# A decoder layer on one core: a later output weight, reordered last steps, and output low halves ahead of the maxima

### What is the reference?

```python
x = _layernorm(x + attn(x))                  # cached keys and values, 32 heads of 128
# cross attention: 32 sequences of 64 queries and 64 keys, 32 heads on 8 key heads
q = (query @ Wq + bq).reshape(B, L, NKV, G, HDIM)
k_, v_ = jnp.split(kv @ Wkv + bkv, 2, axis=-1)
scores = jnp.einsum('blkgd,bmkd->bkglm', q, k) * scale
attn = jax.nn.softmax(scores, axis=-1)
o = jnp.einsum('bkglm,bmkd->blkgd', attn, v).reshape(B, L, NHEAD * HDIM)
x = _layernorm(x + o @ Wo + bo)
# feed forward
z = jnp.einsum('bsd,od->bso', x, W) + b
u = jnp.einsum('bsd,edr->ebsr', x, A)        # the low-rank product
m = jnp.einsum('ebsr,ero,e->bso', u, B, p_scores)
gamma = jnp.minimum(C_CLAMP * norm_z / (norm_m + EPS), 1.0)
x = _layernorm(x + z + gamma * m)
```

### What does the change do?

It has three parts. First, the fourth output weight of each group is loaded, and split by ScalarE and GpSimd, in step 1 of the group, behind the halves of the output on ScalarE, and no longer in step 0; its low half is computed on GpSimd, where VectorE did it. Second, on VectorE the low halves of the output come right behind the transpose of the scores, ahead of the maxima (in the last step, behind the sums). Third, in the last two steps TensorE does the transposes of the feed-forward tiles and the first feed-forward products ahead of the output projection, the second low-rank product goes between the last values and the last projection, and the other engines' orders and the PSUM banks follow that.

```diff
 def blocks_at(g, s):
     if s == 0:
-        return [("wo2", 4 * g + j) for j in range(4)]
+        return [("wo2", 4 * g + j) for j in range(3)]
...
+def late_block(g, s):
+
+    return [("wo2", 4 * g + 3)] if s == 1 else []
...
     for n in range(STEPS):
-        line += [("ctx", t) for t in tiles_at(n // 4, n % 4)] + blocks_at(n // 4, n % 4)
+        g, s = n // 4, n % 4
+        line += late_block(g, s) + [("ctx", t) for t in tiles_at(g, s)] + blocks_at(g, s)
...
+LAST_BANKS = [(("w", STEPS - 1, 0), 3), (("w", STEPS - 1, 1), 1)]
...
         def low_on_dve(kind, n):
-            return (kind == "wo2" and n % 2 == 1) or ...
+            return (kind == "wo2" and n % 4 == 1) or ...
# GpSimd
                 work = blocks_at(g, s)
+                for a in late_block(g, s):
+                    weight2(*a)
                 for tt in tiles_at(g, s):
                     weight2("ctx", tt)
+                if n == STEPS - 2:
+                    for a in work:
+                        weight2(*a)
                 gate.wait_ge(rec_done, (2, n))
...
-                for a in work:
-                    weight2(*a)
+                if n != STEPS - 2:
+                    for a in work:
+                        weight2(*a)
# ScalarE
                 if n >= 1:
                     out2_hi(n - 1)
                     next_value_hi(n - 1)
+                for a in late_block(g, s):
+                    weight2(*a)
                 for m, j in units(n)[:1]:
                     query2_hi(m, j)
-                if last:
+                if n >= STEPS - 2:
                     for tt in early_x3(n):
                         tile_high("x3", tt)
+                if n == STEPS - 2:
+                    for a in work:
+                        weight2(*a)
                 gate.wait_ge(max_done, (2, "sub", n))
                 act.activation(flat(P2[:, :, :]), flat(P2[:, :, :]), ACT.Exp, scale=SCALE).then_inc(
                     exp_done((2, n)), 1)
+                if n == STEPS - 2:
+                    low_rank_hi(0)
...
-                if not last:
+                if n < STEPS - 2:
                     for tt in early_x3(n):
                         tile_high("x3", tt)
-                if n == STEPS - 2:
-                    low_rank_hi(0)
-                for a in work[:2]:
-                    weight2(*a)
+                    for a in work:
+                        weight2(*a)
                 if g + 1 < GG:
                     key2_hi(g + 1, s)
-                for a in work[2:]:
-                    weight2(*a)
# VectorE
                 dve.transpose(flat(P2[:, :, :]), flat(P2[:, :, :])).then_inc(sm_done(("rows", n)), 1)
+                if 1 <= n < STEPS - 1:
+                    out2_lo(n - 1)
...
-                if n >= 1:
-                    out2_lo(n - 1)
+                if 1 <= n < STEPS - 2:
                     next_value_lo(n - 1)
-                if last:
+                if n >= STEPS - 2:
                     for tt in early_x3(n):
                         tile_low("x3", tt)
                 gate.wait_ge(exp_done, (2, n))
                 dve.tensor_reduce(sm2[:, :], pv, AX.X, ALU.add).then_inc(sm_done(("half", n)), 1)
+                if last:
+                    out2_lo(n - 1)
...
+                if n == STEPS - 2:
+                    low_rank_lo(0)
...
+                if last:
+                    z_out(1)
                 add_out2(n - 1, 0)
                 add_out2(n - 1, 1)
...
+            out2_lo(STEPS - 1)
             statistics(pairs2(GG - 1, 2), 2)
-            z_out(1)
-            out2_lo(STEPS - 1)
# TensorE
-                if last:
-                    for tt in early_x3(n):
-                        turn_acc("x3", tt)
-                    linear(0)
-                project2(n - 1, 0)
-                project2(n - 1, 1)
-                if not last:
+                if n >= STEPS - 2:
                     for tt in early_x3(n):
                         turn_acc("x3", tt)
                 if n == STEPS - 2:
                     low_rank(0)
                 if last:
+                    linear(0)
                     linear(1)
+                project2(n - 1, 0)
+                project2(n - 1, 1)
+                if n < STEPS - 2:
+                    for tt in early_x3(n):
+                        turn_acc("x3", tt)
...
             values2(STEPS - 1)
+            low_rank(1)
             project2(STEPS - 1, 0)
             project2(STEPS - 1, 1)
...
-                if tt % 4 == 3 and tt // 4 + 1 < 4:
+                if tt % 4 == 3 and 2 <= tt // 4 + 1 < 4:
                     low_rank(tt // 4 + 1)
```

More of the change, by code:

```diff
@@ L510, in low_on_dve @@
         def low_on_dve(kind, n):
-            return (kind == "wo2" and n % 2 == 1) or (kind == "x" and (n < 6 or n >= HT and n % 2 == 0)) or (kind, n) in (("wq", 0), ("wq", 1), ("wk", 0), ("wv", 0))
+            return (kind == "wo2" and n % 4 == 1) or (kind == "x" and (n < 6 or n >= HT and n % 2 == 0)) or (kind, n) in (("wq", 0), ("wq", 1), ("wk", 0), ("wv", 0))
         def wait_split(gate, kind, n):
@@ L1297, in bank_order @@
             at = {("u", q): ps_u for q in range(1, 4)}
-            for key, b in FIRST_BANKS:
+            for key, b in FIRST_BANKS + LAST_BANKS:
                 at[key] = q_banks[b]
@@ L1312, in bank_order @@
                     put(("q", m, j))
-                if n == STEPS - 1:
-                    for tt in early_x3(n):
-                        put(("x3", tt))
-                if n >= 1:
-                    put(("w", n - 1, 0))
-                    put(("w", n - 1, 1))
-                if n < STEPS - 1:
+                if n >= STEPS - 2:
                     for tt in early_x3(n):
@@ L1323, in bank_order @@
                     put(("u", 0))
+                if n >= 1:
+                    put(("w", n - 1, 0))
+                    put(("w", n - 1, 1))
+                if n < STEPS - 2:
+                    for tt in early_x3(n):
+                        put(("x3", tt))
                 if n == 0:
@@ L1330, in bank_order @@
                         put(("v", g + 1, s))
-            put(("w", STEPS - 1, 0))
-            put(("w", STEPS - 1, 1))
             for tt in range(HT, NT):
@@ L1719, in vector_program @@
                     statistics(pairs2(g, n - STEPS + 2), 2)
-                if n == STEPS - 2:
-                    low_rank_lo(0)
-                for a in work[:2]:
+                for a in work:
                     weight2(*a)
@@ L2032, in tensor_program @@
                          4: (kv_lo, ("k", 0, 0)), 5: (kv_lo, ("k", 0, 1)), 6: o_free[2], 7: o_free[3]})
-            first_bank = dict(FIRST_BANKS)
+            own_bank = dict(FIRST_BANKS + LAST_BANKS)
             ring = [1]
@@ L2042, in q_bank @@
             def q_bank(key, released):
-                if key in first_bank:
-                    b = first_bank[key]
+                if key in own_bank:
+                    b = own_bank[key]
                 else:
@@ L2168, in low_rank @@
                 else:
-                    gate.wait_ge(ff_lo, ("u", q - 1))
                     if q == 1:
                         bank_free(2)
+                    else:
+                        gate.wait_ge(ff_lo, ("u", q - 1))
                     ps = ps_u
```

### What did one profiled run look like?

How to read it: one execution, slowest core, us unless ns; L and a number is a source line. 1 busy time by engine, 2 the same in 40 slices (tenths; PEclk the granted TensorE clock), 3 DMA queues, 4 the chain that set the end, 5 groups by cost and what they waited for, 6 DMA issues and landing times.

```text
span 2821.9 us, 64147 instructions
## 1 busy us (share of the span) xinstructions
PE 2714.6 (96%) x26496; PEld 2377.7 (84%) x26496; DVE 2004.8 (71%) x4021; ACT 1544.4 (55%) x3207; POOL 1595.9 (57%) x1363
## 2 busy tenths in 40 slices
PE   7999999999999999999999999999999999999977
PEld 6888889888888888888888888788878887878756
DVE  6667666666676666666666777777777787777777
ACT  5566665665666656656656545444445455444435
POOL 6888887888777666667666733232225322222325
PEclk9999999999999999999999999999999999999999
DMA  5223313323333231332122221111112111111111
GB/s 174 86 83 101 101 60 99 108 74 91 101 96 133 82 89 47 85 88 82 51 81 81 68 80 43 33 43 44 42 34 70 36 42 39 37 42 34 31 30 60
DMA packets 91484, 197.71 MB, mean 70 GB/s; under 512 B 20664, under 2 KB 21304, under 8 KB 89144
## 3 DMA queue, kind: packets, MB, share of 16 engines
q1 hardware_dynamic: 71480, 154.80, 19.2%
q10 hardware_dynamic: 17664, 34.61, 3.6%
q0 software_dynamic: 2048, 4.20, 0.5%
HBM read 176.78 MB, written 16.78 MB: 69 GB/s over the span
## 4 chain that ended last, share of the span: by engine, by line
PE 86%; DVE 7%; issue 3%; POOL 2%; ACT 2%; DMA 0%; ACTq 0%; SPq 0%; DVEq 0%
PE bank L1846 30%; PE big L1846 27%; PE big L1918 14%; PE bank L1938 12%; PE big L1938 3%; POOL ptl L792 1%; DVE xol L1500 1%; DVE P L1673 1%; DVE nmx L1403 0%; DVE P L1409 0%; DVE z L1535 0%; DVE stat L1774 0%; DVE P L1676 0%; DVE mx L1678 0%; DVE P L1684 0%
## 5 line engine op out<-in xcount | busy, mean ns | idle before, releaser
L792 POOL TENSOR_TENSOR ptl<-P,pth 128x576 fp32r<-128x576 f32 x512 | 725.1, 1435 | 236.7 <-ACT pth L968 236.0
L959 ACT ACTIVATE P<-big,nmx 128x576 f32<-128x576 f32 x512 | 378.6, 740 | 403.3 <-DVE nmx L1403 398.2
L1409 DVE STREAM_TRANSPOSE P<-P 128x576 f32<-128x576 f32 x512 | 387.6, 767 | 150.1 <-ACT P L959 147.9
L1938 PE MATMUL bank<-pth,v 32*128 32x256 f32 x4608 | 425.4, 281 | 5.8 <-DVE qTl L1398 1.4
L1938 PE MATMUL big<-pth,v 32*128 32x256 f32 x4608 | 425.5, 281 | 0.0
L868 POOL TENSOR_TENSOR P<-P,sm 128x512 f32<-128x512 f32 x64 | 67.3, 1051 | 603.2 <-DVE sm L1699 603.2
L1938 PEld LDWEIGHTS bank<-pth,v 32*128 32x128 f32 x4608 | 384.0, 187 | 18.1 <-issue 15.4
L968 ACT ACTIVATE pth<-P 128x576 fp32r<-128x576 f32 x512 | 347.6, 682 | 51.5 <-DVE P L1409 48.7
L1403 DVE TENSOR_REDUCE nmx<-big 128x1 f32<-128x576 f32 x512 | 372.5, 745 | 3.2 <-PE big L1918 1.1
L1938 PEld LDWEIGHTS big<-pth,v 32*128 32x128 f32 x4608 | 364.6, 187 | 0.0
L1938 PE MATMUL bank<-ptl,v 32*128 32x256 f32 x2304 | 350.7, 278 | 0.0
(11 more groups left out here) (291 smaller groups left out, 8021.5 us busy)
## 6 DMA issues: line engine op xcount, KB each, us to landing
rall<-kept_r ACTq DMA_DIRECT2D x64, 512.0 KB
raw<-in_wo SPq DMA_DIRECT2D x64, 256.0 KB
raw<-in_xWq SPq DMA_DIRECT2D x64, 256.0 KB
raw<-in_xWo SPq DMA_DIRECT2D x64, 256.0 KB
raw<-in_wq SPq DMA_DIRECT2D x62, 256.0 KB
v<-kept_v SPq DMA_DIRECT2D x24, 448.0 KB
v<-kept_v SPq DMA_DIRECT2D x68, 128.0 KB, 3.3
raw<-in_xWkv SPq DMA_DIRECT2D x32, 256.0 KB
```

The source lines that it names most:

```text
L792: pool.tensor_tensor(third_columns(ptl, i), blocks_of(i), f(third_columns(pth, i)), ALU.subtract).then_inc(p_low(i), 1)
L959: act.activation(P[:, i % PSLOTS, :].rearrange("p (k n) -> p k n", k=2), ps_s[i % 2][:, :, 0:HALF], ACT.Exp, bias=nmx[:, i % 8:i % 8 + 1], ...
L1409: dve.transpose(P[:, i % PSLOTS, :], P[:, i % PSLOTS, :]).then_inc(p_turned(i), 1)
L1938: m = pe.matmul(ps_o[a][:, 0:256], v[r, s, l, :], p[r, lo:hi + 1:hi - lo, block_of(b), :, :], start=first, stop=final)
```

### What were the times without the change?

| | us |
|---|---|
| median of three runs | 2830.79 (2828.39 to 2831.15) |
| the profiled execution's own time | 2823.69 |
| its span in the profile | 2821.9 |
| TensorE (PE) busy | 2714.6 (96%) |
| VectorE (DVE) busy | 2004.8 (71%) |
| ScalarE (ACT) busy | 1544.4 (55%) |
| GpSimd (POOL) busy | 1595.9 (57%) |

### Faster or slower?

Faster: a run takes 2.7% less time than it did.

The change makes the kernel faster: 2752.86 us (median of four, 2750.93 to 2757.09) against 2829.59 us, a ratio of 0.9732, 95% interval [0.9715, 0.9749].

The account below looks back on a forecast made before the run. TensorE, busy about 96% of the cross-attention steps, was the limit, so its stalls counted. Terms of 33, 16, 6 and 2.75 us summed to 58 us, less 8 given back: 50 us net, 2780 us, range 2765 to 2800.

Parts of the forecast that it names:

- The transfer as the cause of the nine stalls: Step 57 and like stalls: ScalarE waits 2.38 us on the fourth output weight's transfer, delaying score copies, softmax and low half.
- The size of the nine stalls: One stall per even group, plus step 61: about 33 us of the 35.6 us waits and 16 us of slow clock.
- the 1.8 us read off this one stall: Behind step 57's stall, 24 matmuls took 7.32 us against 5.51 us later; this slow-clock cost was counted for nine stalls.
- besides: On VectorE the output's low half also moves ahead of the maxima; no gain of its own was counted.
- the 14.7 us that the prediction quoted: Cross-attention steps: up to 14.7 us more of TensorE's waiting, behind the low half of the attention output (L1500).
- the 7.2 us of step 62: TensorE's gap in step 62, to be mostly filled by the transposes and the low-rank product, worth about 6 us.
- The 8 us given back: New short waits, and a last step still bound by its softmax chain, may take 8 us off the 58 us.
- The price: Every step: exponentials up to 1.41 us later, hidden by 2.36 us slack; if not hidden, 90 us, 2871 us; slower 0.03.
- The last steps: Filling step 62's gap gives about 6 us; moving the second low-rank product behind the last values gives 2.75 us.

### Why was the prediction wrong, point by point?

**Main cause, shown.** In the cross attention of the kernel before, TensorE stood still for the low half of the attention output in step 1 of every even group of four steps, and in step 61. Its idle time in these nine steps was 33.6 us, and 1.1 us after the change. Step 57 of the kernel before shows it:

```profile
2624.22 1.41 DVE L1500 SCALAR_TENSOR_TENSOR xol<-big,bqk,xoh 128x512 fp32r<-128x512 f32 x2
...
2625.73 0.48 PE L1846 MATMUL big<-xwoh,xoh 128*128 128x512 f32 x1 [3.30 <-issue]
```

The low half ends at 2625.63, and TensorE starts 0.10 us behind it. The same 0.10 us stands there in all nine stalls, and in what is left of them in the kernels with one cause removed, so the idle time put down to "issue" is a wait for that half. It came late for two reasons at once: ScalarE waited for the transfer of the group's fourth output weight ahead of its copies of the scores (2.38 us in step 57), and VectorE made the low half only behind the maxima and the subtraction. Loading and splitting that weight one step later gave 46.0 us alone, making the low half ahead of the maxima 47.5 us alone, and both together 73.8 us of the 77 us. They overlap by 19.7 us, because either one takes most of the same stall: 3.3 us of idle time in step 57 became 0.99 us with the later weight alone, 0.82 us with the earlier low half alone, and nothing with both. In the nine steps of these stalls the granted clock was at its lower level, 0.50, for 34 us before, for 3.4 us with either one alone, and never with both: either one alone takes back nearly all of the slow clock.

**The transfer as the cause of the nine stalls: right as the larger part.** With the fourth transfer left out (the third block's data split twice in its place) and every order as before, the kernel took 2786.85 us, 42 us less, and the wait in step 57 fell from 3.3 to 1.48 us. The nine steps gave 30.6 us of the 48.7 us that the whole change took from them. The split of that weight, ahead of the score copies on ScalarE and of their sums on VectorE, keeps a share of the rest.

**The size of the nine stalls: right in sum, in part by luck.** The prediction counted 33 us of idle time and 16 us of slow clock, 49 us. Step 1 of the eight even groups lost 42.3 us and step 61 lost 6.4 us, 48.7 us. The clock was a full third of it: right behind the stall of step 57 the granted clock was 0.50, its level of 1.2 GHz, for 3.4 us, and matmuls of 512 columns started every 0.43 us, against every 0.23 us at the full clock of 2.4 GHz; the 24 matmuls took 7.32 us before and 5.44 us after. The Trainium skill, "TensorE: Matmul & The Clock Gate", in the section "Wait — 56ns, not 53.3ns?", gives 426.7 and 215.7 ns from start to start for 512 columns at 1.2 and 2.4 GHz. The trace agrees at the lower level and shows some 10 ns more at the upper one. But the 1.8 us read off this one stall was not the cost of each: in step 17 the clock did not fall at all, and in steps 9 and 61 it was at 0.50 for 6.8 us.

**The step that failed: stalls beyond the nine, and the worth of the earlier low half.** The prediction named the earlier low half only as something that comes "besides", gave it no term, and counted no gain outside the nine stalls and the last steps. The steps outside gave 20.8 us: steps 10 and 42 gave 9.0, step 1 of the odd groups 6.4, all others 5.4. With the earlier low half alone these steps gave 13.0 us, with the later weight alone 5.3 us.

In steps 10 and 42 the fourth weight has no part: VectorE still normalises two tiles when the scores are there and starts its sums some 3 us late (4.4 us into step 10, where it is 1.3 us in step 60), the low half came late with them, and TensorE waited 2.87 us in each. That wait stayed at 2.87 us with the later weight alone and fell to 1.17 us with the earlier low half alone, where the two steps fell by 7.6 us.

Step 1 of each odd group had a wait of its own. In six of them, 0.3 to 0.5 us went with the earlier low half alone and became 0.75 us with the later weight alone, as the maxima's exchange ahead of the low half (four small VectorE operations) took 1.75 us there, beside GpSimd's split of the late weight, and not 0.76 us. In the seventh, step 29, 2.42 us became 0.14 us with the later weight alone and 2.94 us with the earlier low half alone. With the fourth transfer left out all seven waits went, and these steps fell by 6.5 us. The 5.4 us of the other steps are not traced: their idle time fell by only 0.2 us. The waits of TensorE in the kernel before, from 1600 us on, named the low half, beside the 14.7 us that the prediction quoted, in other rows too (total us, times, longest):

```profile
PE bank L1846 <- DVE xol L1500: 4.9, 8, 2.5
PE big L1839 <- DVE xol L1500: 2.4, 1, 2.4
```

Of all these the prediction used only the 7.2 us of step 62.

**The 8 us given back: wrong.** They were set aside for new short waits. Ahead of step 62 TensorE's idle time in the steps fell from 46.4 to 4.3 us, and all waits for the probabilities' low half come to 3.7 us, 2.4 of them in step 63. The price was real and hidden, as the prediction argued: the slack of that low half went from 2.36 to 1.61 us. The delay of the softmax is less than the low half's 1.41 us: before, the low half filled VectorE's wait for the exponential, and now VectorE waits 0.70 us there.

**The last steps: over-sized.** Step 62 was to give 6 us and gave 5.1 us, of which the later weight and the earlier low half, without the new order of the last steps, gave 2.1 us. It lost 2.5 us to a collision: GpSimd's splits of the last weights now run beside VectorE's maxima and subtraction, and with those splits put back step 62 fell from 15.0 to 12.5 us. The second low-rank product was to give 2.75 us, the time of its matmuls, and gave nothing that can be told: with it put back into the loop the kernel took 2751.86 us, against 2752.86. In the loop it had filled a wait; moved out, TensorE waits 2.0 us there for the product's halves, which come only behind the third tile's linear part. From step 63 on the kernel was 2.8 us longer than before, so that the two terms, 8.75 us, came to 2.3 us.

**In sum.** The terms for the nine stalls held (49 us), the two terms for the last steps (8.75 us) were too large, 20.8 us outside these steps had no term, and 8 us were taken off. In the two traces that makes some 22 us; the other 5 us of the 27 us by which the forecast of 2780 us was too long lie between the profiled executions and the medians, and no step is known for them.

**Left open.** Whether the new order of the last two steps is worth anything in time: the whole change and the change without it differ by less than the intervals (0.9732 and 0.9741). The trace shows 3.0 us less in step 62. The rest of the kernel from step 63 on was 1.8 us longer with the new order than without it, but that stretch also varies with the clock: with the fourth transfer left out, which changes nothing there, it was 3.0 us longer than before at the same idle time.

### What carries over to other kernels?

A stall has every operation between the late event and the waiting engine in its chain, so it can be cut at the head (the wait) or at the tail (the order behind it). The gains of two such cuts are not to be added (46.0 and 47.5 us here, and 73.8 us together), and each also works on stalls that the other doesn't touch. When an operand is moved ahead in every step, add up all waits of that operand's reader, by step, and not only those of the stall that was looked at. Matmuls taken out of a loop save nothing where the loop's own chain on the other engines sets the pace, and they only uncover a wait.

### What did the hardware show that was not expected?

Two VectorE operations with both inputs in SBUF were held up while GpSimd ran a two-input operation. In step 62 of the kernel after a maximum of 128x16 took 1.32 us where it takes 0.18 us: it started at 2642.72, beside GpSimd's split from 2642.71 to 2644.00, and ended at 2644.04. The subtraction behind it took 1.70 us, against 0.69 us, beside the next split. With GpSimd's splits put back behind the probabilities' low half the two took 0.18 and 0.69 us again. The low half of the output, which reads one input from PSUM, took 1.41 us (two halves) beside GpSimd's split of the late weight in step 57 as elsewhere. So the earlier low half also puts such an operation beside GpSimd's split, where in the kernel with the later weight alone the maxima's exchange had stretched from 0.76 to 1.49 us.

The Trainium skill, "SBUF — State Buffer", in the section "Who interferes with whom", calls the port pair that the two engines share an exclusive lock: a VectorE instruction with two SBUF inputs contends with a GpSimd instruction that reads SBUF, and the order of issue decides which one blocks. By the same section an instruction with at most one SBUF input, outside the two-port modes, does not contend. The trace agrees: the maximum, which began 0.01 us behind the split, ended 0.04 us behind it, the subtraction, 0.69 us alone, ended 0.55 us behind the next split, and the operation with an input in PSUM kept its 1.41 us.
